# Results of the last experts scattered back to token order inside their own stage, loop unrolled over 39 tiles, empty rows laid out early

## Chip, core and metric

The kernel runs on one core of one Trainium2 chip. The metric is the device time of one execution in microseconds (us); the median of the runs counts. The engines are PE (TensorE, the matmuls), PEld (its weight loads), DVE (VectorE), ACT (ScalarE), POOL (GpSimd) and SP (SyncE, which issues DMAs).

## What is computed

Two layers over 4096 tokens of 128 numbers, each layer an attention-like part and a mixture of experts. Only the last part matters here: a router picks one of 8 experts for each token, and that expert alone is applied to it.

```python
scores = jnp.einsum('bsh,he->bse', x, wr) + br
expert_id = jnp.argmax(scores, axis=-1)
h = jnp.einsum('bsh,ehf->ebsf', x, w1) + b1[:, None, None, :]      # 128 -> 512
h = jax.nn.gelu(h, approximate=False)
y = jnp.einsum('ebsf,efh->ebsh', h, w2) + b2[:, None, None, :]     # 512 -> 128
out = jnp.einsum('ebsh,bse->bsh', y, one_hot)
# and in the caller: x = x + L1_ffn(layernorm(x))
```

## The kernel before

The program is a row of blocks with a barrier between them: attention, first experts (`moe0_block`), the state-space layer (`mamba_block`, whose last block also makes the normalised rows of the last experts), and the last experts (`moe1_block`). Tokens lie in 32 tiles of 128. `moe1_block` has three blocks.

**Routing and sorting.** DVE works out in a chain of small instructions which expert each token has, and from that a slot for each token (`slot`), so that tokens of one expert stand together and each expert begins on a new tile of 128 slots. At most 40 tiles of slots (`SORTED`) can be needed. SP fills the 40 tiles of the tensor `sorted_in` (`xs_d`) in HBM with zeros from a zeroed buffer `blank` (L1475, 5 DMAs). POOL then waits for the slots and the zeros and sends the normalised rows with 32 indirect DMAs, one for each tile of tokens, to their slots (L1557, a scatter). Beside it PE, ACT and DVE add the bias b2 to `x` (L1497, L1505, L1549).

**The experts.** A hardware loop of 5 rounds of 8 tiles. SP loads 4 tiles of sorted rows at a time (`xin`, two halves). POOL fetches for each tile the 526 KB of its expert's weights with an indirect DMA (L1600, `w`, 8 buffers), for which DVE first copies 4 row numbers out of `w_row` (L1667, `row_now`). PE turns the rows (L1608), multiplies up (L1626), and one tile later down (L1614); ACT applies Gelu (L1644); DVE empties PSUM on both sides (L1657 `xsT`, L1663 `yo`); ACT stores 4 tiles of results at a time to `sorted_out` (L1637).

**The way back.** POOL gathers the 32 tiles of results back in token order with 32 indirect DMAs (L1692), DVE adds them to `x` in two halves (L1700), and SP stores each half (L1706).

The lines below are those of the profile.

Of the kernel before, what the change touches and what calls it, by code (L numbers as in the profile page):

```python
# [21 lines left out]
P = 128  # L22
# [805 lines left out]
def moe0_block(nc, x, xT, wgate, gbias, lower4, wg, wu, wd, sel, ident, identb):  # L828
# [4 lines left out]
    with ExitStack() as ctx:  # L833
# [3 lines left out]
        with ExitStack() as rc:  # L837
# [80 lines left out]
        up_ps, silu_ready, prod_ready, hid_ready, y_ps, y_out, y_turned, added = (sem(n) for n in (  # L918
            "up_ps", "silu_ready", "prod_ready", "hid_ready", "y_ps", "y_out", "y_turned", "added"))
# [78 lines left out]
def mamba_block(nc, x, xT, skip_w, in_w, conv_w, conv_b, wdbc, wd2, wd2_b, a_log, w_d, out_w, ident, bc_d, passed, half, norm_sems, delta, rows, v, wr, br):  # L998
# [7 lines left out]
    with ExitStack() as ctx:  # L1006
# [311 lines left out]
        with ExitStack() as c4:  # L1318
# [9 lines left out]
            y_ps, added, routed, scored = (sem(n) for n in ("y_ps", "added", "routed", "scored"))  # L1328
# [4 lines left out]
            def _(pe):  # L1333
# [9 lines left out]
                def turn(q):  # L1343
                    pe.wait_ge(norm_ready, t0 + (q + 1) * G)
                    if q >= 3:
                        pe.wait_ge(evicted, q0 + q - 2)
                    for t in range(G):
                        pe.transpose(psT[:, q % 3, t * P:(t + 1) * P], rows[:, q * G + t, :], ident[:]).then_inc(turned, 1)
# [56 lines left out]
            @block.gpsimd  # L1405
            def _(pool):
                for q in range(NG):
                    pool.wait_ge(var_ready, q0 + q + 1)
                    pool.tensor_tensor(power[:, group(q)], spread[:, group(q)], half[:, 0:G], ALU.pow).then_inc(rstd_ready, 1)

            @block.scalar
# [21 lines left out]
SORTED = 40  # L1433
LOOKAHEAD = 8
# [3 lines left out]
def moe1_block(nc, x, xT, rows, v, wr, br, upper, ones, numbers, b2, ident, w_rows, xs_d, ys_d, passed, out):  # L1438
# [7 lines left out]
    with ExitStack() as ctx:  # L1446
# [4 lines left out]
        with ExitStack() as rc:  # L1451
# [9 lines left out]
            blank = rb("blank", [P, 8, E])  # L1461
# [3 lines left out]
            (steps, turned, evicted, hot_ready, counted, b2_ps, b2_added, blank_ready, blanked,  # L1465
             sorted_) = (rc.enter_context(nc.semaphore(f"r1_{n}")) for n in (
                "steps", "turned", "evicted", "hot_ready", "counted", "b2_ps", "b2_added", "blank_ready",
                "blanked", "sorted"))
# [93 lines left out]
        ROUNDS = SORTED // TR  # L1562
        w = sb("w", [P, TR, ROW1])
        row_now = sb("row_now", [P, 2, 4], I32)
        xin = sb("xin", [P, 2, 4, E])
        xsT = sb("xsT", [P, 2, P])
        hid = sb("hid", [P, 2, HC, P])
        yo = sb("yo", [P, 2, 4, E])
# [3 lines left out]

        xsT_ready, h_ps, hid_ready, y_out = two = [sem(n) for n in ("xsT_ready", "h_ps", "hid_ready", "y_out")]
        y_ps, x_ps, row_ready = sem("y_ps"), sem("x_ps"), sem("row_ready")
        experts = ctx.enter_context(ExitStack())
        block = experts.enter_context(nc.Block())

        @block.sync
        def _(sp):
            start_at_one(sp, *y_stored)  # L1580
            for z in two:
                sp.sem_inc(z, 2)
            for z in (y_ps, x_ps):
                sp.sem_inc(z, TR)
            with sp.Fori(0, ROUNDS) as r:
                for h in range(2):
                    sp.wait_ge(x_ps, TR * r + 4 * h + 4)
                    sp.dma_start(xin[:, h], xs_d[bass.ds((TR * r + 4 * h) * P, 4 * P), :].rearrange("(t p) e -> p t e", p=P)).then_inc(x_loaded[h], 16)
            for h in range(2):
                sp.wait_ge(x_loaded[h], 16 * ROUNDS)  # L1590

        @block.gpsimd
        def _(pool):
            with pool.Fori(0, ROUNDS) as r:
                for s in range(TR):
                    j = TR * r + s
                    pool.wait_ge(row_ready, 2 * r + s // 4 + 1)
                    pool.wait_ge(y_ps, j + 1)
                    pool.sem_inc(passed, 1)
                    pool.indirect_dma_start(w[:, s, :], None, w_rows[:], bass.IndirectOffsetOnAxis(ap=row_now[:, s // 4, s % 4:s % 4 + 1], axis=0)  # L1600
                                            ).then_inc(w_loaded[s], 16)

        @block.tensor
        def _(pe):
            def turn(r, s):
                pe.wait_ge(x_loaded[s // 4], 16 * r + 16)
                pe.wait_ge(xsT_ready, TR * r + s + 1)
# [243 lines left out]
```

## Time and profile before

| | us |
|---|---|
| median of 3 runs | 2208.53 (2204.36 to 2209.02) |
| the profiled execution, its time | 2209.2 |
| the profiled execution, its span | 2207.4 |
| last experts in the span, from the first instruction of the routing block (1992.99) | 214.4 |
| of it the gathers and what follows them (from 2157.35) | 50.05 |

The profiled execution is another one than the runs of the median; its time is the span and 1.8 us around it. A start in the trace is counted from the start of the span.

### The profile page before, as it was taken

The page shows a single profiled execution, that of the slowest core. Times are in us where ns is not written, and L with a number is a line of the kernel's source. Part 1 is how long each engine was busy: PE and PEld are TensorE (multiplying, and loading weights), DVE is VectorE, ACT ScalarE, POOL GpSimd, SP SyncE. Part 2 cuts the span into 40 slices and gives each one's busy share as a digit, 9 for nine tenths or more (in the row PEclk, how much of TensorE's full clock was granted, in tenths as well). Part 3 has the DMA queues.
Part 4 walks back from the last instruction along what each step waited for, and adds up shares of the span by engine and source line. Part 5 has one row for each costly group of instructions (what it writes and reads, how often), then busy time and mean ns, then how long its engine had stood idle before and what let it go on. Part 6 is the DMA issues. An engine that isn't in the chain of part 4 may idle for free. (4 is left out here: it accounts for less than half of the span.)

```text
span 2207.4 us, 52868 instructions
## 1 busy us (share of the span) xinstructions
PE 1754.3 (79%) x20198; PEld 1236.7 (56%) x20330; DVE 1504.7 (68%) x3363; ACT 1224.1 (55%) x2295; POOL 1189.5 (54%) x795
## 2 busy tenths in 40 slices
PE   3899999999999999989759997763565656565680
PEld 2688888888888888879723332321222222254680
DVE  5788888888888888861354444657999999972120
ACT  5677777777777777753412222555555555541350
POOL 4466666666666666640100000106999999945335
PEclk9899999999999999989779999787999999995795
DMA  2122222222222222236200000003444444402672
GB/s 86 47 58 60 58 60 61 56 61 59 60 60 57 60 59 59 60 101 200 82 0 0 0 0 16 0 10 124 152 153 152 154 151 156 167 11 81 215 261 81
DMA packets 214342, 181.64 MB, mean 82 GB/s; under 512 B 157528, under 2 KB 182048, under 8 KB 214112
## 3 DMA queue, kind: packets, MB, share of 16 engines
q1 hardware_dynamic: 201024, 150.62, 23.4%
q0 software_dynamic: 7808, 25.25, 3.3%
q8 instruction: 154, 2.52, 0.5%
q10 hardware_dynamic: 5280, 2.62, 0.4%
q14 instruction: 76, 0.62, 0.1%
HBM read 134.36 MB, written 44.04 MB: 81 GB/s over the span
## 5 line engine op out<-in xcount | busy, mean ns | idle before, releaser
L692 POOL TENSOR_TENSOR at_prob_l<-at_prob 128x1152 bf16<-128x1152 f32 x257 | 541.8, 2108 | 142.9 <-ACT at_prob L487 137.8
L487 ACT ACTIVATE at_prob<-at_psS 128x384 f32<-128x384 f32 x774 | 379.3, 490 | 200.3 <-PE at_psS L343 125.3
L1214 PE MATMUL ms_psY<-ms_part_y,ident 128*128 128x512 f32 x512 | 263.4, 641 | 158.9 <-DVE ms_part_y L1299 124.4
L343 PE MATMUL at_psS<-at_q,at_k 80*128 80x128 bf16 x2322 | 362.6, 220 | 0.0
L342 PE MATMUL at_psS<-at_q,at_k 128*128 128x128 bf16 x2322 | 360.4, 219 | 0.6 <-ACT at_prob L487 0.6
L565 DVE CUSTOM_DVE_ANT_0 at_seen<-at_psM,w_causal 128x384 bf16<-128x384 f32 (+3 forms) x530 | 275.6, 520 | 73.2 <-PE at_psM L354 66.2
L1259 POOL TENSOR_TENSOR ms_inject<-ms_du,ms_b_all 128x1024 f32<-128x1024 f32 x128 | 301.1, 2353 | 20.0 <-DVE xT L1292 14.1
L372 PE MATMUL at_psO<-at_vp,at_prob 128*128 128x65 bf16 x2304 | 288.3, 193 | 0.0
L374 PE MATMUL at_psO<-at_vp,at_prob_l 128*128 128x65 bf16 x2304 | 288.1, 194 | 0.0
L1230 ACT ACTIVATE ms_decay<-delta,mb_aneg 128x512 f32<-128x512 f32 x256 | 177.0, 692 | 199.4 <-DVE xT L1292 199.3
L373 PE MATMUL at_psO<-at_vp,at_prob 128*128 128x64 bf16 x2304 | 286.0, 191 | 0.0
L1214 PEld LDWEIGHTS ms_psY<-ms_part_y,ident 128*128 128x128 f32 x512 | 91.8, 197 | 329.4 <-DVE ms_part_y L1299 236.4
L354 PE MATMUL at_psM<-at_k,at_q 80*128 80x384 bf16 (+3 forms) x795 | 261.5, 329 | 11.2 <-DVE at_q L550 3.8
L372 PEld LDWEIGHTS at_psO<-at_vp,at_prob 128*128 128x128 bf16 x2304 | 219.6, 98 | 53.8
L194 POOL TENSOR_TENSOR ln_power<-ln_spread,half 128x4 f32<-128x4 f32 (+1 forms) x24 | 31.1, 1299 | 405.3 <-DVE ln_spread L129 405.2
L373 PEld LDWEIGHTS at_psO<-at_vp,at_prob 128*128 128x128 bf16 x2304 | 215.2, 98 | 54.1
L343 PEld LDWEIGHTS at_psS<-at_q,at_k 80*128 80x128 bf16 x2322 | 226.3, 97 | 8.4 <-issue 0.6
L342 PEld LDWEIGHTS at_psS<-at_q,at_k 128*128 128x128 bf16 x2322 | 222.4, 98 | 9.2 <-ACT at_prob L487 0.8
L353 PE MATMUL at_psM<-at_k,at_q 128*128 128x384 bf16 (+3 forms) x664 | 211.0, 318 | 9.0 <-DVE at_rpart L568 6.9
L374 PEld LDWEIGHTS at_psO<-at_vp,at_prob_l 128*128 128x128 bf16 x2304 | 212.8, 96 | 0.0
L568 DVE TENSOR_REDUCE at_rpart<-at_psM 128x1 f32<-128x512 f32 (+1 forms) x265 | 165.6, 625 | 54.5 <-PE at_psM L354 40.9
L1292 DVE TENSOR_TENSOR_SCAN xT<-ms_decay,xT,ms_inject 128x512 f32<-128x512 f32 x128 | 164.2, 1283 | 13.7
(240 smaller groups left out, 3943.4 us busy)
## 6 DMA issues: line engine op xcount, KB each, us to landing
ms_b_all<-bc_rows SPq DMA_DIRECT2D x64, 512.0 KB, 4.9
ms_c_all<-bc_rows SPq DMA_DIRECT2D x64, 512.0 KB, 3.7
v_by_token<-at_vs SPq DMA_DIRECT2D x33, 512.0 KB, 3.2
at_vp<-v_by_token SPq DMA_DIRECT2D x528, 32.0 KB, 2.2
heads_out<-at_outs SPq DMA_DIRECT2D x512, 32.0 KB, 1.9
xT<-heads_out SPq DMA_DIRECT2D x32, 512.0 KB, 3.3
sorted_in<-r_blank SPq DMA_DIRECT2D x5, 512.0 KB, 6.0
m_xin<-sorted_in SPq DMA_DIRECT2D x10, 256.0 KB, 6.0
```

The costliest lines, as they stand in the source:

```text
L342: pe.matmul(out, k1[:, slot, key, :], q1[:, slot, t, :], start=n == 0, stop=False, skip_group_check=True)
L343: ins = pe.matmul(out, k2[0:KAUG, slot, key, :], q2[0:KAUG, slot, t, :], start=False, stop=key < t, skip_group_check=True)
L353: pe.matmul(out, q1[:, slot, t, :], k1[:, slot, lo:hi, :], start=True, stop=False, skip_group_check=True)
L354: pe.matmul(out, q2[0:KAUG, slot, t, :], k2[0:KAUG, slot, lo:hi, :], start=False, stop=True, skip_group_check=True).then_inc(max_full, 1)
L372: pe.matmul(both, ph_, v1, start=key == 0 and idx % 4 == 0, stop=False, skip_group_check=True)
L373: pe.matmul(low, ph_, vl, start=False, stop=False, skip_group_check=True)
L374: ins = pe.matmul(both, pl, v1, start=False, stop=key == t, skip_group_check=True)
L487: act.activation(prob[:, ph % PBUFS, j * 384:(j + 1) * 384], psS[:, (3 * ph + j) % 2, 0:384], ACT.Exp, scale=HD ** -0.5).then_inc(probs, 1)
L565: dve.tensor_tensor_reduce(seen[:, ring, 0:(hi - lo) * P], scores, causal[:, (PT - hi + lo) * P:PT * P], 1.0, -3e38, ALU.add, ALU.max, row ...
L692: pool.tensor_tensor(prob_l[:, ph % PBUFS, :], prob[:, ph % PBUFS, :], prob_h[:, ph % PBUFS, :], ALU.subtract).then_inc(low_probs, 1)
L1214: ins = pe.matmul(psY[:, c, half], ident[:], part_y[:, v % 3, half], start=False, stop=n == NS - 1)
L1259: pool.tensor_tensor(inject[:, v % 2, :], du[:, b % 2, c, :], b_all[:, v // CH % 3, :], ALU.mult).then_inc(inject_ready, 1)
```

## The change

The 32 gathers at the end are gone. Instead each tile of results is sent from SBUF to its tokens' rows in HBM as soon as it is computed, by a scatter of POOL in the experts' block (`send`). For this a sorted row carries its token's number as a 129th word: POOL writes the numbers into the normalised rows in the block before (`token_no`), and DVE copies them out of each loaded `xin` (`take_ids`). Slots that no token takes have the number of a spare row behind the 4096 tokens: so `sorted_in` is now laid out by one DMA from HBM to HBM (`blank_rows`), in the block of the first experts. There are 39 tiles of slots in place of 40. The loop is written out, so `w_row` is used directly and DVE copies no row numbers. The last block loads the results in token order with 8 plain DMAs of SP, adds in 8 pieces, and ACT stores each piece.

```diff
@@ moe0_block, second block
+            wide = lambda d: d.rearrange("(p t) e -> p (t e)", p=P)
+            sp.dma_start(wide(xs_d), wide(blank_rows)).then_inc(blanked, 16)
+            sp.wait_ge(blanked, 16)
@@ mamba_block, last block
             @block.gpsimd
             def _(pool):
+                pool.tensor_copy(rows[:, :, E].bitcast(I32), token_no).then_inc(numbered, 1)
                 for q in range(NG):
...
-                        act.activation(rows[:, n, :], x[:, n, :], ACT.Identity, bias=shift[:, n:n + 1], scale=power[:, n:n + 1]).then_inc(norm_ready, 1)
+                        act.activation(rows[:, n, 0:E], x[:, n, :], ACT.Identity, bias=shift[:, n:n + 1], scale=power[:, n:n + 1]).then_inc(norm_ready, 1)
@@ moe1_block, routing and sorting
-SORTED = 40
-LOOKAHEAD = 8
+SORTED = 39
+LOOKAHEAD = 9
-            @block.sync
-            def _(sp):
-                sp.wait_ge(blank_ready, 1)
-                for k in range(SORTED // 8):
-                    sp.dma_start(xs_d[k * 8 * P:(k + 1) * 8 * P].rearrange("(t p) e -> p t e", p=P), blank[:]).then_inc(blanked, 16)
-                sp.wait_ge(blanked, 16 * (SORTED // 8))
...
-                dve.memset(blank[:], 0.0).then_inc(blank_ready, 1)
...
                 pool.wait_ge(hot_ready, 3)
-                pool.wait_ge(blanked, 16 * (SORTED // 8))
@@ moe1_block, the experts
+            for f, h, n in FOURS:
+                if f >= 8:
+                    sp.wait_ge(x_ps, f - 4)
+                    sp.wait_ge(ids_ready, f // 4 - 1)
+                sp.dma_start(xin[:, h, 0:n], xs_d[f * P:(f + n) * P, :].rearrange("(t p) e -> p t e", p=P)).then_inc(x_loaded[h], 16)
...
+            def fetch(j):
+                if j >= TR:
+                    pool.wait_ge(y_ps, j - TR + 1)
+                pool.indirect_dma_start(w[:, j % TR, :], None, w_rows[:], bass.IndirectOffsetOnAxis(ap=w_row[:, j:j + 1], axis=0)
+                                        ).then_inc(w_loaded[j % TR], 16)
+
+            def send(j):
+                pool.wait_ge(y_out, j + 1)
+                pool.indirect_dma_start(ys_d[:], bass.IndirectOffsetOnAxis(ap=ids[:, j:j + 1], axis=0), yo[:, j % TR, :],
+                                        None).then_inc(y_stored[j // 4 % 2], 16)
+
+            for j in range(TR):
+                fetch(j)
+            for j in range(SORTED):
+                if j + TR < SORTED:
+                    fetch(j + TR)
+                send(j)
...
+            def take_ids(f, h, n):
+                dve.tensor_copy(ids[:, f:f + n], xin[:, h, 0:n, E].bitcast(I32)).then_inc(ids_ready, 1)
+
+            def take_y(j):
+                dve.wait_ge(y_ps, j + 1)
+                if j >= TR:
+                    dve.wait_ge(y_stored[j // 4 % 2], 64 * (j // TR))
+                dve.tensor_copy(yo[:, j % TR, :], psY[:, j % 2, 0:E]).then_inc(y_out, 1)
@@ moe1_block, the way back
-                for k in range(TILES):
-                    pool.indirect_dma_start(rows[:, k, :], None, ys_d[:], bass.IndirectOffsetOnAxis(ap=slot[:, k:k + 1], axis=0)
-                                            ).then_inc(fetched[k // 16], 16)
...
+                for q in range(TILES // 4):
+                    sp.dma_start(back[:, 4 * q:4 * q + 4, :], by_tile(ys_d, q)).then_inc(fetched[q], 16)
...
+                for q in range(TILES // 4):
+                    dve.wait_ge(fetched[q], 16)
+                    xt = x[:, 4 * q:4 * q + 4, :]
+                    dve.tensor_tensor(xt, xt, back[:, 4 * q:4 * q + 4, :], ALU.add).then_inc(added, 1)
...
+                for q in range(TILES // 4):
+                    act.wait_ge(added, q + 1)
+                    act.dma_start(by_tile(out, q), x[:, 4 * q:4 * q + 4, :]).then_inc(stored, 16)
```

What PE, ACT and DVE do for a tile of the experts is otherwise the same, in the same order.

POOL's instructions of the last two blocks before: the scatters of the sort, then the body of the experts' loop (its first fetches; `m_w` are the weight buffers, `m_row_now` the row numbers), in which each fetch waits for DVE's row numbers and for the tile that frees its buffer.

```order
L1557 DMA sorted_in<-delta,m_slot 5120x128 [waits r1_blanked,r1_hot_ready]
L1557 DMA sorted_in<-delta,m_slot 5120x128 x31
L1451 UNCONDITIONAL_BRANCH [waits r1_sorted]
L1592 UNCONDITIONAL_BRANCH [waits barrier_Pool_Activation_PE_DVE_SP_gather]
L1594 UNCONDITIONAL_BRANCH
L1594 ISA
L1598 ISA [waits m1_row_ready]
L1600 DMA m_w<-in_w_rows,m_row_now 128x1028 [waits m1_y_ps]
L1598 REGISTER_ALU [waits m1_row_ready]
L1600 DMA m_w<-in_w_rows,m_row_now 128x1028 [waits m1_y_ps]
```

The same place of POOL now: the sort waits for the slots alone, and in the experts' block 8 fetches stand ahead, then fetch and send by turns.

```order
L1545 UNCONDITIONAL_BRANCH [waits barrier_Pool_Activation_PE_DVE_SP_gather]
L1549 DMA sorted_in<-delta,m_slot 4992x129 [waits r1_hot_ready]
L1549 DMA sorted_in<-delta,m_slot 4992x129 x31
L1456 UNCONDITIONAL_BRANCH [waits r1_sorted]
L1579 UNCONDITIONAL_BRANCH [waits barrier_Pool_Activation_PE_DVE_SP_gather]
L1584 DMA m_w<-in_w_rows,m_w_row 128x1028 x8
L1584 DMA m_w<-in_w_rows,m_w_row 128x1028 [waits m1_y_ps]
L1589 DMA expert_out<-m_yo,m_ids 9088x128 [waits m1_y_out]
L1584 DMA m_w<-in_w_rows,m_w_row 128x1028 [waits m1_y_ps]
L1589 DMA expert_out<-m_yo,m_ids 9088x128 [waits m1_y_out]
```

Behind what stood there alone, POOL now has a second indirect DMA for each tile; the 32 gathers that followed in a block of their own are gone.

SP's instructions of the last three blocks before, from the zero rows to the stores:

```order
L1471 UNCONDITIONAL_BRANCH [waits barrier_Pool_Activation_PE_DVE_SP_release]
L1475 DMA sorted_in<-r_blank 128x8x128 [waits r1_blank_ready]
L1475 DMA sorted_in<-r_blank 128x8x128 x4
L1451 UNCONDITIONAL_BRANCH [waits r1_blanked]
L1578 UNCONDITIONAL_BRANCH [waits barrier_Pool_Activation_PE_DVE_SP_release]
...
L1683 UNCONDITIONAL_BRANCH [waits m1_x_loaded1,m1_x_loaded0]
L1702 UNCONDITIONAL_BRANCH [waits barrier_Pool_Activation_PE_DVE_SP_release]
L1706 DMA out<-x 128x16x128 [waits f1_added] x2
L1684 UNCONDITIONAL_BRANCH [waits f1_stored]
```

And SP's now, from the experts' block to the end:

```order
L1569 UNCONDITIONAL_BRANCH [waits barrier_Pool_Activation_PE_DVE_SP_release]
L1575 DMA m_xin<-sorted_in 128x4x129 x2
L1575 DMA m_xin<-sorted_in 128x4x129 [waits m1_ids_ready,m1_x_ps] x7
L1575 DMA m_xin<-sorted_in 128x3x129 [waits m1_ids_ready,m1_x_ps]
L1676 UNCONDITIONAL_BRANCH [waits m1_x_loaded1,m1_x_loaded0]
L1683 UNCONDITIONAL_BRANCH [waits barrier_Pool_Activation_PE_DVE_SP_release]
L1686 DMA xT<-expert_out 128x4x128 x8
L1677 UNCONDITIONAL_BRANCH
```

The zero rows are gone from it (their DMA stands in the first experts' block), its last block loads instead of storing, and the stores stand on ACT.

## Rows read from the trace of the kernel before

**Rows 1.** The page: the span, and the chain that ended last, by line.

```profile
span 2207.4 us, 52868 instructions
POOL delta L1692 1%; DMA delta<-sorted_out,m_slot 0%; DVE x L1700 0%; POOLq L1684 0%; PEldq L1684 0%
```

**Rows 2.** Groups by line in 1900:2208: busy, mean of one, idle before.

```profile
L1600 POOL DMA_INDIRECT m_w<-in_w_rows,m_row_now x40 | 37.5, 938 | 56.5 <-DVE m_row_now L1667 39.0 <-issue 11.8 <-SPq L1584 5.6
L1692 POOL DMA_INDIRECT delta<-sorted_out,m_slot x32 | 31.2, 976 | 26.9 <-PEq L1684 17.5 <-issue 9.4
```

**Rows 3.** Timeline, routing and sorting: start, duration, engine, line.

```profile
1992.99 0.91 DVE L1510 MEMSET r_blank<- 128x1024 f32 x1 [0.56 <-PEq L1318]
1993.93 5.78 SPq L1475 DMA_DIRECT2D sorted_in<-r_blank  x5
2002.81 0.18 DVE L1539 CAST m_slot<-r_place 128x32 int32<-128x32 f32 x1
2005.53 1.21 POOL L1557 DMA_INDIRECT sorted_in<-delta,m_slot  x1 [20.40 <-SPq L1451]
2044.93 0.96 POOL L1557 DMA_INDIRECT sorted_in<-delta,m_slot  x1 [0.30 <-issue]
```

**Rows 4.** Timeline, first tiles of the experts.

```profile
2050.31 0.24 DVE L1667 COPY m_row_now<-m_w_row 128x4 int32<-128x4 int32 x2 [28.39 <-PEq L1451]
2051.51 0.99 POOL L1600 DMA_INDIRECT m_w<-in_w_rows,m_row_now  x1 [5.62 <-SPq L1584]
2057.36 2.05 PE L1626 MATMUL m_psH<-m_xsT,m_w 128*128 128x128 f32 x8 [2.74 <-DMA m_w<-in_w_rows,m_row_now]
2062.00 2.08 PE L1614 MATMUL m_psY<-m_w,m_hid 128*128 128x128 f32 x8 [0.67 <-ACT m_hid L1644]
2066.79 1.06 PE L1626 MATMUL m_psH<-m_xsT,m_w 128*128 128x128 f32 x8
2068.69 1.06 PE L1626 MATMUL m_psH<-m_xsT,m_w 128*128 128x128 f32 x8
```

**Rows 5.** Timeline, end of the experts and the way back.

```profile
2157.35 0.95 POOL L1692 DMA_INDIRECT delta<-sorted_out,m_slot  x1 [17.49 <-PEq L1684]
2179.83 1.98 POOL L1692 DMA_INDIRECT delta<-sorted_out,m_slot  x1 [0.30 <-issue]
2197.09 0.94 POOL L1692 DMA_INDIRECT delta<-sorted_out,m_slot  x1 [0.30 <-issue]
2178.71 2.29 DVE L1700 TENSOR_TENSOR x<-x,delta 128x2048 f32<-128x2048 f32 x1 [25.69 <-DMA delta<-sorted_out,m_slot]
2181.03 21.30 SPq L1706 DMA_DIRECT2D out<-x  x2
2199.63 2.29 DVE L1700 TENSOR_TENSOR x<-x,delta 128x2048 f32<-128x2048 f32 x1 [18.63 <-DMA delta<-sorted_out,m_slot]
```

**Rows 6.** DMA issues in 1900:2208: KB each, us to landing.

```profile
m_xin<-sorted_in SPq DMA_DIRECT2D x10, 256.0 KB, 6.0
out<-x SPq DMA_DIRECT2D x2, 1024.0 KB, 5.3
m_w<-in_w_rows,m_row_now POOLq DMA_INDIRECT x40, 6.3
sorted_in<-delta,m_slot POOLq DMA_INDIRECT x32, 2.2
```

**Rows 7.** Stretches: length, PE, PEld, DVE, ACT, POOL busy, clock, DMA share, GB/s.

```profile
1155.00:1210.00 55.00, 53.53 (x127) 20.15 (x125) 23.21 (x35) 13.91 (x21) 0.00 (x0) 1.00 0.00 0
1650.00:1705.00 55.00, 33.92 (x66) 11.33 (x64) 52.71 (x50) 29.06 (x42) 53.68 (x35) 0.97 0.47 156
2008.00:2045.00 37.00, 13.19 (x56) 9.98 (x53) 3.86 (x6) 2.35 (x4) 27.85 (x31) 0.50 0.15 52
2115.00:2120.00 5.00, 2.92 (x22) 2.29 (x21) 1.15 (x5) 2.56 (x6) 3.74 (x4) 1.00 0.90 284
2204.00:2205.00 1.00, 0.00 (x0) 0.00 (x0) 0.00 (x0) 0.00 (x0) 0.00 (x0) 0.50 1.02 290
```

More of the change, by code:

```diff
@@ L1430, with moe1_block @@
 NUMBERS = [(0, 256), (256, 288), (288, 336), (336, 337)]
-SORTED = 40
-LOOKAHEAD = 8
+SORTED = 39
+LOOKAHEAD = 9
 ROW1 = 1028
-def moe1_block(nc, x, xT, rows, v, wr, br, upper, ones, numbers, b2, ident, w_rows, xs_d, ys_d, passed, out):
+def moe1_block(nc, x, xT, rows, v, wr, br, upper, ones, numbers, b2, ident, w_rows, xs_d, ys_d, back, out):
     NE, HC = 8, 4
@@ L1589, in _ @@
             for h in range(2):
-                sp.wait_ge(x_loaded[h], 16 * ROUNDS)
+                sp.wait_ge(x_loaded[h], 16 * len(FOURS[h::2]))
         @block.gpsimd
         def _(pool):
[L1594 to L1601, printed above, removed]
+            def fetch(j):
[3 more added lines that the diff above has]
+                                        ).then_inc(w_loaded[j % TR], 16)
@@ new lines, in send @@
+            def send(j):
[8 more added lines that the diff above has]
+                send(j)
+            for h in range(2):
+                pool.wait_ge(y_stored[h], 16 * sum(n for _, k, n in FOURS if k == h))
@@ new lines, in down @@
+            def down(j):
+                pe.wait_ge(hid_ready, j + 1)
+                if j >= 2:
+                    pe.wait_ge(y_out, j - 1)
+                for c in range(HC):
+                    ins = pe.matmul(psY[:, j % 2, 0:E], hid[:, j % 2, c, :], w[:, j % TR, 512 + c * E:512 + (c + 1) * E], start=c == 0, stop=c == HC - 1)
+                ins.then_inc(y_ps, 1)
+            turn(0)
+            for j in range(SORTED):
+                if j + 1 < SORTED:
+                    turn(j + 1)
+                up(j)
+                if j:
+                    down(j - 1)
@@ L1633, in _ @@
+            down(SORTED - 1)
         @block.scalar
         def _(act):
-            def store(r, h):
-                act.wait_ge(y_out, TR * r + 4 * h + 6)
-                act.dma_start(ys_d[bass.ds((TR * r + 4 * h) * P, 4 * P), :].rearrange("(t p) e -> p t e", p=P), yo[:, h]).then_inc(y_stored[h], 16)
-            with act.Fori(0, ROUNDS) as r:
-                for s in range(TR):
-                    act.wait_ge(h_ps, TR * r + s + 3)
-                    act.wait_ge(y_ps, TR * r + s + 7)
-                    for c in range(HC):
-                        ins = act.activation(hid[:, s % 2, c, :], psH[:, s % 2, c * P:(c + 1) * P], ACT.Gelu, bias=w[:, s, 1024 + c:1025 + c])
-                    ins.then_inc(hid_ready, 1)
-                    if s == 5:
-                        store(r, 0)
-                store(r, 1)
@@ L1649, in _ @@
[L1649 to L1650 removed]
+            for j in range(SORTED):
+                act.wait_ge(h_ps, j + 1)
+                if j >= 2:
+                    act.wait_ge(y_ps, j - 1)
+                for c in range(HC):
+                    ins = act.activation(hid[:, j % 2, c, :], psH[:, j % 2, c * P:(c + 1) * P], ACT.Gelu, bias=w[:, j % TR, 1024 + c:1025 + c])
+                ins.then_inc(hid_ready, 1)
         @block.vector
         def _(dve):
[L1654 to L1657 removed]
@@ L1683, in moe1_block @@
+            for j in range(SORTED):
+                if j % 4 == 0:
+                    dve.wait_ge(x_loaded[j // 4 % 2], 16 * (j // 8 + 1))
+                    take_ids(*FOURS[j // 4])
+                if j + 1 < SORTED:
+                    take_x(j + 1)
+                if j:
+                    take_y(j - 1)
+            take_y(SORTED - 1)
         experts.close()
         with ExitStack() as fc:
-            fetched = [fc.enter_context(nc.semaphore(f"f1_fetched{q}")) for q in range(2)]
+            fetched = [fc.enter_context(nc.semaphore(f"f1_fetched{q}")) for q in range(TILES // 4)]
@@ L1695, in _ @@
+            @block.sync
+            def _(sp):
+                for q in range(TILES // 4):
+                    sp.dma_start(back[:, 4 * q:4 * q + 4, :], by_tile(ys_d, q)).then_inc(fetched[q], 16)
             @block.vector
             def _(dve):
-                for q in range(2):
-                    dve.wait_ge(fetched[q], 256)
-                    xt = x[:, 16 * q:16 * q + 16, :]
-                    dve.tensor_tensor(xt, xt, rows[:, 16 * q:16 * q + 16, :], ALU.add).then_inc(added, 1)
-            @block.sync
```

141 lines of the change are left out of this document (53 added, 88 removed).

## Prediction

> **What bounds the kernel now.** I read the page first, then the timeline from 1990 to the end, then the groups by line and the DMA issues of the last 308 us, and last the stretches with clock and DMA share. The page says that the chain that ended last is made of POOL's gathers L1692 [rows 1]. That chain is short (1% a step), so it has to be read as a place: everything before the last experts is left as it is, and the change can only move what stands behind the first instruction of the routing block at 1992.99 [rows 3].
>
> From there the timeline has four pieces. *Routing*: a chain of DVE instructions gives the slots at 2002.81 + 0.18 = 2002.99, but POOL's first scatter starts at 2005.53, and what it waited for is SP's block, the zero rows: 5 DMAs issued in 5.78 us, begun only when the memset of 0.91 us was done [rows 3]. *Sorting*: 32 scatters, the first at 2005.53, the last at 2044.93, so 39.40 / 31 = 1.27 us each, with nothing beside them that lasts as long [rows 3]. *Experts*: from 2051.51 to the gathers at 2157.35 [rows 4, 5], 105.8 us. *Way back*: 32 gathers, 39.74 / 31 = 1.28 us each, an add of 2.29 us, a store; from 2157.35 to the end of the span 50.05 us [rows 1, 5]. So POOL's issue of indirect DMAs is what ends last in two of the four pieces, some 80 us.
>
> In the experts' piece it isn't yet. PE starts its up-multiplications of successive tiles at 2066.79 and 2068.69, a cadence of 1.90 us [rows 4]. POOL needs 0.938 us for a fetch and 0.30 us between two [rows 2, 5], 1.24 us a tile, and stands idle 56.5 us before its 40 fetches [rows 2].
>
> **The sum.** It is made against the profiled execution (span 2207.4, time 2209.2), which is 0.7 us above the median of the runs.
>
> *Start of the sort.* The memset goes, so the slots come 0.91 us sooner, at 2002.08, and the zeros are no longer waited for: at best the first scatter moves from 2005.53 to 2002.1, 3.4 us. Against it: a semaphore has to arrive (0.1 or 0.2 us), and DVE's work on tables in SBUF now runs beside the first scatters. What that costs shows at another place: a gather that DVE's add of 2.29 us overlapped took 1.98 us in place of 0.94 [rows 5], 1.04 more. Bounds for the loss are 0.1 and 0.2 + 1.04; I take 0.5, because those instructions are short. **−2.9.** The Trainium skill, "GPSIMD Engine Reference", section "Key points", says that GpSimd shares its SBUF interfaces with VectorE and collides with instructions of two SBUF inputs; the add is one, and the trace agrees with its 1.98 us; it would put this loss nearer the upper bound.
>
> The new layout of the empty rows costs nothing where it stands: in the first experts' stage a stretch of 55 us has PE busy 53.53 us and a DMA share of 0.00 [rows 7], SP has no other work there, and 2.6 MB at the 290 GB/s of a store [rows 7] is 9 us of a stage of several such stretches. If the cover were gone it would cost these 9 us. Nor does POOL's copy of 32 token numbers in the block before: POOL is ahead of the first variance there by the time that PE needs for its first output. The one load more (16 KB of token numbers) joins a list of loads.
>
> *Sort.* 32 scatters again, of 516 bytes a row in place of 512. POOL's 1.27 us stays; the DMAs are used at a share of 0.15 in it [rows 7]. **0.**
>
> *Start of the experts.* From the last scatter's start (2044.93) to the first instruction of the new block (DVE, 2050.31) it is 5.38 us, but POOL's first fetch starts at 2051.51, since it waits for the row numbers and for SP's counting of semaphores [rows 3, 4]. Both waits are gone: **−1.2** (bounds 0 and −1.2). The first fetch is then at 2051.51 − 2.9 − 1.2 = 2047.4; call it F.
>
> *Experts.* POOL has to issue 39 fetches and 39 sends. A send is priced as the sort's scatter, 1.27 us, a fetch 1.24. The first 8 fetches run free. The ninth waits for the first tile's last down-multiplication, in the trace at 2062.00 + 2.08 = 2064.08, 12.6 us behind the first fetch [rows 4]; nothing in that stretch changes. From F + 12.7 POOL has 31 fetches and 39 sends: 31 × 1.24 + 39 × 1.27 = 88.0 us, which means 2.51 us a tile, more than PE's 1.90. So POOL becomes the bound of this piece, and PE, ACT and DVE hide behind it. Is anything else later? The pair moves 526 KB of weights and two times 66 KB in 2.51 us, 262 GB/s, where 284 GB/s went by in a stretch with PE at full clock and POOL issuing [rows 7]; a fetch landed in 6.3 us in the crowd [rows 6] and has 17 us. Rows of x land in 6.0 us [rows 6] and have 4 tiles, 10 us. DVE waits for a buffer of results until four sends have landed; these are sent 5 to 8 tiles ahead, 12 us or more, against 2.2 us of landing [rows 6]. A late tile would hold up PE, but not POOL, whose send of a tile stands 8 fetches behind that tile's own fetch. At the end 8 sends follow without fetches. The last send starts at F + 12.7 + 88.0 − 1.27 = F + 99.4; its tile, fetched at F + 88.0, is ready some 6.3 + 4 us later (the weights, two sets of matmuls of 1.06 us, Gelu, copies), 1 us ahead of it. So the last send is at 2146.8.
>
> *Switch.* As behind the sort's last scatter, 5.38 us: 2152.2.
>
> *Way back.* 8 loads and 8 stores of 262 KB, 4.19 MB together. A store of 512-byte rows runs at 290 GB/s with the DMA engines full [rows 7]; the 1.05 MB of `out` land 5.3 us after issue [rows 6], 3.6 us of it data, so 1.7 around it. If loads and stores share the same full engines: 14.5 + 1.7 us, and 0.6 for the add of the last piece (2.29 / 4): 16.8 us. The other bound is loads of 7.2 us that run beside the stores, 7.2 + 1.7 + 0.6 + two pieces of 0.9: 11.3. I take 16.8, because a stretch of mixed traffic at share 1.0 or so never carried twice the bytes. By the formula of the Trainium skill, "DMA: Bandwidth & Descriptors", section "Anatomy of one DMA" (2.0 us and bytes at 436 GB/s), the same bytes would be an estimate of 11.6 us, and the sum 5 us lower; the 290 GB/s of rows of 512 bytes speak against it here.
>
> The span ends at 2152.2 + 16.8 = 2169.0, where it ended at 2207.4: **−38.4 us**, of them 33.3 in the way back. The median goes from 2208.53 to 2170.1; I say **2170**.
>
> **Rivals.** *The last block at the low bound* (loads and stores side by side): 2152.2 + 11.3, so 2164.6. For it: reads and writes go in different directions. Against: the share counts an engine as busy either way.
>
> *The rows of 516 bytes are slow.* A load of 4 tiles that lands in 12 us in place of 6.0 is 2 us later than its 10 us; 8 such loads, +16, and 2186. Against: it needs a doubling, and at 0.15 of the DMAs in the sort there is room. [...]
>
> *POOL slows down when fetches and sends alternate*: its 0.938 and 0.96 us come from uniform rows, and each send's wait or DVE's copies beside it may add. At 0.25 us more on 70 of them: +17.5, and 2187.6. Against: 40 fetches beside the same two copies of DVE a tile took 938 ns on average [rows 2].
>
> *Slower than before: PE's clock drops.* PE now has gaps in each tile. At 1.2 GHz (0.50 in the rows) a tile costs 2.05 + 2.08 and a turn, 4.6 us [rows 4]; 38 of them make the experts 175 + 12.7 against F + 99.4, and the kernel 2258. It decides from 3.5 us a tile on (38.4 us over 38 tiles added to 2.51). Against: with PE busy 2.92 of 5 us, and 33.92 of 55, the granted clock was 1.00 and 0.97 [rows 7], and here it would be busy some 2.4 of 2.51.
>
> **Numbers.** The forecast with its small bounds (2166 to 2176) 0.68; last block at the low bound 0.10; slow rows 0.07; slower POOL 0.12; clock 0.03. The range is 2161 to 2188: it takes in all but the clock and a worse POOL. A measurement of this kernel tells from no change what is over 0.2%, some 4.4 us. Only the clock ends slower; no case lies within: faster 0.96, same 0.01, slower 0.03.
>
> **What would show it.** POOL's first scatter near 2002.5; its first fetch 5.4 us behind the last scatter; in the experts fetch and send by turns, 0.3 us apart, with no waits after the ninth fetch, and PE waiting for weights at clock 1.00; the last send 99 us behind the first fetch; first load of the last block 5.4 us behind it, the last store's landing 17 us on. Wrong would be: POOL waiting for `m_yo`, PE waiting for `m_xin`, gaps over 0.4 us between POOL's DMAs, a last block over 20 us.

## The result, and the profile after

The changed kernel takes 2174.25 us (median of 4 runs, 2172.3 to 2178.93), the one before 2207.31 us (4 runs beside it): a ratio of 0.9855, 95% interval 0.9835 to 0.9875, so the gain is clear of the noise. The forecast was 2170 us. The page of the profiled execution (time 2172.3 us) begins so:

```profile
span 2170.3 us, 52661 instructions
```

The timeline of the changed kernel from the routing block to the end answers to [rows 3 to 5]: start, duration, engine, line, operation, and in brackets the idle time before it and what ended it.

```profile
1990.14 0.27 DVE L1505 MEMSET r_first_of<- 128x256 f32 x1 [0.40 <-PEq L1321]
1999.06 0.18 DVE L1533 CAST m_slot<-r_place 128x32 int32<-128x32 f32 x1
1999.61 1.42 POOL L1549 DMA_INDIRECT sorted_in<-delta,m_slot  x1 [17.16 <-DVEq L1534]
2039.20 0.96 POOL L1549 DMA_INDIRECT sorted_in<-delta,m_slot  x1 [0.30 <-issue]
2044.56 0.92 SPq L1575 DMA_DIRECT2D m_xin<-sorted_in  x2
2045.31 0.99 POOL L1584 DMA_INDIRECT m_w<-in_w_rows,m_w_row  x1 [5.15 <-POOLq L1456]
2056.55 0.94 POOL L1584 DMA_INDIRECT m_w<-in_w_rows,m_w_row  x1 [1.54 <-PE m_psY L1624]
2133.19 0.95 POOL L1584 DMA_INDIRECT m_w<-in_w_rows,m_w_row  x1 [0.31 <-issue]
2141.87 0.29 DVE L1661 COPY m_yo<-m_psY 128x128 f32<-128x128 f32 x1 [1.15 <-PE m_psY L1624]
2144.61 0.96 POOL L1589 DMA_INDIRECT expert_out<-m_yo,m_ids  x1 [0.30 <-issue]
2153.74 5.67 SPq L1686 DMA_DIRECT2D xT<-expert_out  x8
2165.63 0.69 DVE L1693 TENSOR_TENSOR x<-x,xT 128x512 f32<-128x512 f32 x1 [0.82 <-DMA xT<-expert_out]
```

The first row is where the last routing block begins, 2.85 us earlier than in [rows 3]. That is not shown to be the change's doing: the seven programs of this study that have the changed kernel's instructions ahead of this point, itself among them, reach it between 1990.14 and 1995.20 us, and the kernel before, at 1992.99, lies within. So everything below is counted from that instruction: from there to the end of its span the kernel before takes 214.4 us (2207.4 − 1992.99) and the changed one 180.2 (2170.3 − 1990.14), 34.2 less.

The rows show where POOL waits and where it doesn't. From the second scatter on there are 0.30 us between two, and so there are between all DMAs from the ninth fetch at 2056.55 to the last send at 2144.61. The last result was copied at 2141.87, so POOL is not waiting for it. The hole in the table is behind the last send: 9.13 us from its start to SP's first load, and once it is issued no engine computes. The groups by line of 2040 to 2148 say how POOL and the others share the experts:

```profile
L1615 PE MATMUL m_psH<-m_xsT,m_w 128*128 128x128 f32 x312 | 44.9, 289 | 11.9 <-DMA m_w<-in_w_rows,m_w_row 10.2 <-issue 1.6
L1589 POOL DMA_INDIRECT expert_out<-m_yo,m_ids x39 | 38.4, 985 | 11.9 <-issue 8.5 <-DVE m_yo L1661 3.4
L1584 POOL DMA_INDIRECT m_w<-in_w_rows,m_w_row x39 | 37.2, 953 | 18.0 <-issue 7.6 <-PE m_psY L1624 5.2 <-POOLq L1456 5.2
L1661 DVE COPY m_yo<-m_psY 128x128 f32<-128x128 f32 x39 | 11.3, 291 | 70.6 <-PE m_psY L1624 40.5 <-DMA expert_out<-m_yo,m_ids 30.0
```

A fetch costs 0.953 us and a send 0.985, with 0.30 us behind each: 2.54 us a tile. POOL's 3.4 us "for DVE m_yo" are eleven of the usual 0.3 us, and its 5.2 for PE are such gaps too but for 1.5 us at the ninth fetch; PE waits 10.2 us for weights, and DVE 30.0 us for sends to land. In the stretches (length, busy time of PE, PEld, DVE, ACT and POOL, granted clock, DMA share, GB/s) one sees the first tiles, the 70 DMAs, the hole and the way back:

```profile
2045.00:2057.00 12.00, 7.37 (x35) 6.58 (x36) 1.34 (x6) 3.13 (x9) 8.02 (x9) 0.54 0.92 312
2057.00:2146.00 89.00, 74.88 (x630) 70.64 (x628) 18.17 (x82) 42.18 (x148) 67.54 (x70) 0.99 0.76 247
2146.00:2154.00 8.00, 0.00 (x0) 0.00 (x0) 0.00 (x0) 0.00 (x0) 0.00 (x0) 0.50 0.02 8
2154.00:2170.00 16.00, 0.00 (x0) 0.00 (x0) 5.54 (x8) 0.00 (x0) 0.00 (x0) 0.50 0.90 262
```

What fills the hole is seen only at the line that ends the block. Here are two instructions of L1676, the end of the experts' block, and one of L1456, the end of the block with the sort (engine's queue, operation, count, duration in ns as least, median and most, first and last start):

```profile
L1676 POOLq DRAIN  x1: 6412/6412/6412, 2147.1 to 2147.1; - x1
L1676 SPq EVENT_SEMAPHORE  x1: 17/17/17, 2153.7 to 2153.7; - x1
```

```profile
L1456 POOLq DRAIN  x1: 2670/2670/2670, 2041.7 to 2041.7; - x1
```

At the end of a block each engine drains, and then all meet. POOL's drain takes 2.67 us behind the sort's 32 scatters and 6.41 us here, and SP and all others stand until it is done. In the last block, where POOL issues nothing, its drain takes 46 ns:

```profile
L1677 POOLq DRAIN  x1: 46/46/46, 2153.7 to 2153.7; - x1
```

### The profile page after: what moved, and what is told of

Read it like the earlier page. It is cut to its first block and busy times, and to the rows that moved or that the text cites. A ratio compares the mean times of both kernels' runs of the same rounds, so it can differ in the third digit from the quotient of the medians.

```text
span 2170.3 us, 52661 instructions
## 1 busy us (share of the span) xinstructions
PE 1755.6 (81%) x20313; PEld 1231.6 (57%) x20313; DVE 1503.8 (69%) x3364; ACT 1217.6 (56%) x2287; POOL 1196.3 (55%) x802
## 5 line engine op out<-in xcount | busy, mean ns | idle before, releaser
L353 PE MATMUL at_psM<-at_k,at_q 128*128 128x384 bf16 (+3 forms) x795 | 260.2, 327 | 12.8 <-DVE at_rpart L568 6.8
```

The source lines that it names most:

```text
L353: pe.matmul(out, q1[:, slot, t, :], k1[:, slot, lo:hi, :], start=True, stop=False, skip_group_check=True)
```

## The experiments

Theory A is that POOL's drain at the end of a block grows with the indirect DMAs that POOL issued in the block, and that this is the switch's excess. The experiments test it, then each other reason of the prediction, and at the end what is left once the reasons hold. The table gives starts and spans in us; "first load or gather" is that of the way back, and the last column counts from the start of routing to the end of the span.

| kernel | start of routing | last scatter | first fetch | last send | first load or gather | span | start to end |
|---|---|---|---|---|---|---|---|
| before | 1992.99 | 2044.93 | 2051.51 | – | 2157.35 | 2207.4 | 214.4 |
| changed | 1990.14 | 2039.20 | 2045.31 | 2144.61 | 2153.74 | 2170.3 | 180.2 |
| e1_one_block | 1995.20 | 2044.26 | 2050.39 | 2149.80 | 2152.11 | 2168.2 | 173.0 |
| e4_no_refetch | 1992.45 | 2041.50 | 2047.60 | 2130.81 | 2137.40 | 2153.8 | 161.4 |
| e5_blank_late | 1993.41 | 2043.45 | 2049.59 | 2148.88 | 2158.00 | 2174.5 | 181.1 |
| e2_ring16 | 1993.20 | 2042.33 | 2048.47 | 2147.51 | 2156.63 | 2173.0 | 179.8 |
| e3_gather_back | 1993.72 | 2042.79 | 2048.96 | – | 2134.44 | 2184.4 | 190.7 |
| e7_no_barriers | 1992.00 | 2041.13 | 2042.39 | 2142.99 | 2145.30 | 2161.9 | 169.9 |
| e8_sync_fetch | 1991.98 | 2041.10 | – | 2124.22 | 2126.53 | 2143.0 | 151.0 |

**The way back without a block's end ahead of it.**

```diff
             for h in range(2):
                 sp.wait_ge(x_loaded[h], 16 * len(FOURS[h::2]))
+            for h in range(2):
+                sp.wait_ge(y_stored[h], 16 * sum(n for _, k, n in FOURS if k == h))
+            for q in range(TILES // 4):
+                sp.dma_start(back[:, 4 * q:4 * q + 4, :], by_tile(ys_d, q)).then_inc(fetched[q], 16)
...
-        experts.close()
-        with ExitStack() as fc:
```

> The way back is put into the experts' block: SyncE waits for the sends itself and then loads the tiles, so no end of a block stands between the last send and the first load. Theory A (the 3.75 us that the switch took over the forecast are GpSimd's own clean-up ahead of the barrier, 6.41 us in the changed kernel, 2.67 us after the 32 scatters of the sort): the last send stays at the sort's end + 105.4 us, the first load comes when the last send has landed, 2.2 to 2.5 us after its issue and not 9.13 us after it, the clean-up then lies under the way back of 16.6 us, and the kernel takes 2167.5 us, 6.7 us less than the changed one. Rival (the loads must wait for something else that the sends leave behind, such as writes still in flight): the first load is issued early but lands late, at 9 us plus 2.8 us after the last send as now, and the time stays at 2174 us.

Measured: 2169.8 us (5 runs, 2164.44 to 2171.5), ratio to before 0.9823 (0.981 to 0.9837). Two rows of its timeline, and the end of its block:

```profile
2149.80 0.96 POOL L1596 DMA_INDIRECT expert_out<-m_yo,m_ids  x1 [0.30 <-issue]
2152.11 4.82 SPq L1584 DMA_DIRECT2D xT<-expert_out  x8
```

```profile
L1691 POOLq DRAIN  x1: 6412/6412/6412, 2152.3 to 2152.3; - x1
```

The first load stands 2.31 us behind the last send, where it stood 9.13 behind it, and the rest takes 16.1 us (16.56 in the changed kernel). The drain is still there, 6412 ns long, but under the way back. From the start of routing the kernel takes 7.2 us less; the median is 4.5 us less. In the profiled run routing began 5.06 us later than in the changed kernel's (1995.20 against 1990.14), which hides most of the gain there; where it began in the others is not known. The rival falls: the data could be read as soon as the sends had landed.

**Fewer indirect DMAs in the block.**

```diff
             for j in range(SORTED):
-                if j + TR < SORTED:
-                    fetch(j + TR)
                 send(j)
...
-                pe.wait_ge(w_loaded[j % TR], 16 * (j // TR + 1))
+                pe.wait_ge(w_loaded[j % TR], 16)
```

> The 31 fetches of weights inside the loop are left out (from the ninth tile on the weights of an earlier tile are used again, so the output is another one): GpSimd issues 8 fetches and 39 sends in the block, 47 in place of 78. Pace: a tile costs GpSimd 1.27 us, so the tiles go at TensorE's pace of about 1.9 us, against 2.55 us; the last send comes at the ninth tile's time plus 39 x 1.9 = some 24 us earlier than in the changed kernel, and the kernel takes 2147 to 2150 us; were TensorE not the next bound but VectorE or ScalarE, the pace would be over 2.0 us. The clean-up at the end of the block, by theory A (0.082 us for each indirect transfer of the block: 2.67 / 32 and 6.41 / 78): 3.9 us. By a rival, that it goes with the scatters or with the block's end alone: 6.4 us as now, or 3.2 us if only the 39 sends count. By another, that it goes by the bytes moved: about a third of 6.4 us, 1.9 us.

Measured: 2155.91 us (1 run), and these rows, the last three sends and the end of the block:

```profile
2127.53 0.96 POOL L1589 DMA_INDIRECT expert_out<-m_yo,m_ids  x1 [0.94 <-DVE m_yo L1659]
2129.37 0.96 POOL L1589 DMA_INDIRECT expert_out<-m_yo,m_ids  x1 [0.88 <-DVE m_yo L1659]
2130.81 0.96 POOL L1589 DMA_INDIRECT expert_out<-m_yo,m_ids  x1 [0.48 <-DVE m_yo L1659]
```

```profile
L1674 POOLq DRAIN  x1: 3881/3881/3881, 2133.3 to 2133.3; - x1
```

Now POOL waits for each result, 0.94 us but for the last two, and a tile takes 0.94 + 0.96 = 1.90 us, TensorE's pace. The drain is 3.88 us, where the count of all indirect DMAs gives 3.9, the count of sends 3.2, no dependence 6.4 and the bytes 1.9. The time was expected some 6 us too low: 39 tiles at 0.65 us less is 25 us, but the last 8 tiles have no fetch in the changed kernel either (1.27 us each), so only 88.1 − 38 × 1.90 = 15.9 us could go, and 16.1 did (83.2 us from the first fetch to the last send, in place of 99.3).

Together with two runs below, POOL's drain is: 46 ns in the last block of the changed kernel, which has no indirect DMA; 2.670 us behind 32; 3.881 behind 47; 5.860 behind 71; 6.412 behind 78; 9.045 behind 110. That is a straight line: (9.045 − 2.670) / 78 = 0.0817 us each. All of them move 128 rows, of 512, 516 or 4112 bytes, so the length of the rows is not in it; whether it goes by DMAs or by their rows, no run tells. Nor does it go by the length of the block: the block of the second run below (e8) lasts some 135 us and its drain 5.860 us, the experts' block of the changed kernel lasts 103 us and has 6.412.

In all of these every DMA had landed before the drain began. Four other drains don't lie on the line, and there POOL had not waited for that: those of the 40 fetches and the 32 gathers in the kernel before, and the same two in e3 below. Here is the first, with the end of ACT, which was last in that block since it waited for its last store:

```profile
L1683 POOLq DRAIN  x1: 10502/10502/10502, 2137.1 to 2137.1; - x1
L1683 ACTq DRAIN  x1: 14/14/14, 2156.4 to 2156.4; - x1
```

POOL's drain begins while POOL still issues, and ends at 2147.6, 1.7 us after the last fetch has landed (issued at 2138.93, landed 7.0 us later). The others, of 17.864, 8.874 and 17.791 us, also begin early and end 1.4 to 1.7 us after the last landing. So the 0.0817 us is shown only for a drain that begins when all DMAs have landed; how the two parts add up otherwise stays open.

**The blank rows laid out late.**

```diff
+            @block.sync
+            def _(sp):
+                wide = lambda d: d.rearrange("(p t) e -> p (t e)", p=P)
+                sp.dma_start(wide(xs_d), wide(blank_rows)).then_inc(blanked, 16)
+                sp.wait_ge(blanked, 16)
...
                 pool.wait_ge(hot_ready, 3)
+                pool.wait_ge(blanked, 16)
```

> The early layout of the blank rows (HBM to HBM, one transfer, 9.6 us from issue to landing) is moved from the first experts' stage to the start of the last routing block, with the scatters of the sort behind it. Routing's slots are ready 9.1 us after its first instruction, so the transfer, issued a little before that first instruction, lands within 0.5 us of them. Theory (the early layout bought next to nothing; it was hidden either way): +0.0 to +0.6 us against the changed kernel, 2174.3 to 2174.9 us. Rival (beside the end of the stage before, or split in fewer engines, it lands later, or the scatters' start waits for more than the landing): over +2 us.

Measured: 2175.19 us (4 runs, 2174.27 to 2176.54), ratio to before 0.9854 (0.9839 to 0.9869).

```profile
1993.28 0.56 SPq L1474 DMA_DIRECT2D sorted_in<-in_blank_rows  x1
2004.00 1.21 POOL L1554 DMA_INDIRECT sorted_in<-delta,m_slot  x1 [18.28 <-SPq L1453]
```

The transfer lands 9.8 us behind its issue, and the first scatter starts 10.6 us behind the start of routing, where it was 9.5: 1.1 us, and 0.9 at the end. That is more than the 0.0 to 0.6 us expected, and less than the rival's 2. Of the 3.1 us by which the first scatter came sooner (12.54 us behind the start of routing before, 9.47 now), 2.0 are the memset's and the five issues' going; that the layout was early is worth the other 1.1.

**Room for sixteen results.**

```diff
-        yo = sb("yo", [P, TR, E])
+        yo = sb("yo", [P, 16, E])
...
-                if j >= TR:
-                    dve.wait_ge(y_stored[j // 4 % 2], 64 * (j // TR))
+                if j >= 16:
+                    dve.wait_ge(y_stored[j // 4 % 2], 64 * (j // TR - 1))
```

> The tile in SBUF for the experts' results has 16 places in place of 8, so VectorE need not wait for a send to land before it copies a result (30.0 us of such waits in the changed kernel, up to 5.65 us each). Theory (GpSimd's two transfers per tile set the pace, 88.1 us for 70 of them without a gap over 0.31 us, and the waits of VectorE are its slack): the waits go, the pace stays 2.55 us, and the time stays within 0.5 us of the changed kernel, 2174.3 us. Rival (the waits reach GpSimd through late results or late releases of the weights): 2 to 5 us faster.

Measured: 2174.57 us (4 runs, 2171.61 to 2175.42), ratio to before 0.9849 (0.9834 to 0.9864). In the waits of 2040 to 2150 (who, for whom: us in total, times, longest) the 30 us are no longer there; DVE spends them waiting for PE:

```profile
DVE m_yo L1661 <- PE m_psY L1624: 70.0, 39, 2.9
```

From the start of routing it takes 179.8 us against 180.2. Thirty microseconds of waits were worth nothing, since POOL was the bound.

**The scatter undone, the rest kept.** The loop stays written out over 39 tiles and the blank rows early; ACT stores the results in sorted order, and a last block gathers them, adds and stores in two halves.

```diff
-                send(j)
...
+                if j >= 5 and j % 4 == 1:
+                    store(j // 4 - 1)
...
+                for k in range(TILES):
+                    pool.indirect_dma_start(back[:, k, :], None, ys_d[0:SORTED * P, :], bass.IndirectOffsetOnAxis(ap=slot[:, k:k + 1], axis=0)
+                                            ).then_inc(fetched[k // 16], 16)
```

> The scatter of the results alone is undone: the loop stays unrolled over 39 tiles and the blank rows are laid out early, but ScalarE stores the results four tiles at a time in sorted order, and a last block gathers them back with 32 indirect loads on GpSimd, adds and stores in two halves, as before the change. Counted from the first instruction of the last routing block, the kernel before takes 214.4 us to its end and the changed one 180.2. Theory (two indirect transfers per tile set the pace of 2.55 us in the changed kernel; with one the tiles go at TensorE's 1.90 us, as in the run without refetches, whose last result came 138 us after that instruction; then 3 to 4 us of store and switch, then the way back of before, 50 us): 191 to 193 us, some 2186 us in all, 12 us slower than the changed kernel. So of the 34 us some 22 would be the loop's and the start's, and only 12 the scatter's. Rival (the loop of before lost nothing by being a loop; all of the gain is the way back): 210 to 212 us, some 2205 us.

Measured: 2185.89 us (4 runs, 2183.98 to 2186.26), ratio to before 0.9891 (0.9875 to 0.9906).

```profile
L1678 POOLq DRAIN  x1: 8874/8874/8874, 2116.3 to 2116.3; - x1
2116.50 0.94 POOL L1584 DMA_INDIRECT m_w<-in_w_rows,m_w_row  x1 [0.96 <-PE m_psY L1616]
2130.92 0.29 DVE L1663 COPY m_yo<-m_psY 128x128 f32<-128x128 f32 x1 [1.15 <-PE m_psY L1616]
2134.44 0.95 POOL L1687 DMA_INDIRECT xT<-expert_out,m_slot  x1 [17.00 <-PEq L1679]
```

POOL waits 0.96 us for PE at each fetch, so the tiles go at 1.90 us; the experts take 85.5 us from the first fetch to the first gather (2134.44 − 2048.96), where they took 105.8 before and 108.4 with the scatter. The way back is 50.0 us again. From the start of routing it is 190.7 us: 23.7 of the 34.2 us come from the loop written out, the 40th tile left out and the start, and 10.5 from the scatter with the way back that it allows. What made the old loop slow, no run takes apart; its rows show POOL waiting 39.0 us for DVE's row numbers [rows 2], which no longer exist.

**No block's end at all.** Routing and sort join the block too (their PSUM tiles share banks with the experts').

```diff
-            block = rc.enter_context(nc.Block())
...
+            sp.wait_ge(sorted_, 16 * TILES)
             for f, h, n in FOURS:
...
+            pool.wait_ge(hot_ready, 3)
+            for k in range(TILES):
+                pool.indirect_dma_start(xs_d[:], bass.IndirectOffsetOnAxis(ap=slot[:, k:k + 1], axis=0), rows[:, k, :],
+                                        None).then_inc(sorted_, 16)
+            pool.wait_ge(hot_ready, 4)
             for j in range(TR):
                 fetch(j)
```

> On top of the version with the way back in the experts' block, routing and sort are put into that block too, so that no end of a block stands between the last scatter and the first fetch either. Theory A (the clean-up at a block's end costs GpSimd 0.08 us for each indirect transfer of the block, 2.67 us after 32 of them, and all engines wait for it): the first weight fetch comes 1.3 us after the last scatter and not 6.1 us, the load of the sorted rows 2.5 us after it and not 5.4; the end comes 4 to 5 us earlier than with one merge alone, at 168 to 169 us from the first instruction of routing where that one has 173.0 and the changed kernel 180.2; 2162 to 2165 us in all. Rival (the first tile waits for the rows' load, which is slowed by fetches that run beside it): 1 to 2 us of it is left, 2168 us.

Measured: 2162.68 us (5 runs, 2161.28 to 2167.34), ratio to before 0.9792 (0.9778 to 0.9805).

```profile
2041.13 0.96 POOL L1510 DMA_INDIRECT sorted_in<-delta,m_slot  x1 [0.30 <-issue]
2042.39 0.99 POOL L1517 DMA_INDIRECT m_w<-in_w_rows,m_w_row  x1 [0.30 <-issue]
2043.43 73.13 SPq L1498 DMA_DIRECT2D m_xin<-sorted_in  x10
2047.88 0.66 PE L1562 MATMUL m_psX<-ident,m_xin 128*128 128x128 f32 x2 [28.22 <-DMA m_xin<-sorted_in]
2054.75 0.94 POOL L1517 DMA_INDIRECT m_w<-in_w_rows,m_w_row  x1 [2.63 <-PE m_psY L1579]
2142.99 0.96 POOL L1522 DMA_INDIRECT expert_out<-m_yo,m_ids  x1 [0.31 <-issue]
```

The first fetch stands 1.26 us behind the last scatter in place of 6.11. Of these 4.85 us 3.7 are left at the ninth fetch and at the last send, both counted from the last scatter (the send against e1's), and 3.1 at the end (169.9 against 173.0, where 168 to 169 was expected; the way back took 16.6 us and not 16.1). The first tile now waits for the sorted rows. SP issues their load 2.30 us behind the last scatter (5.36 in the changed kernel), but it lands beside the fetches: PE turns the first tile 4.45 us behind that issue, where it took 2.74 in the changed kernel. A part of the rival is true, 1.7 us of the 3.06 that the load was issued sooner. The next run bears it out: its first fetches are over by then, and PE turns the first tile 2.93 us behind the load's issue (2043.39 to 2046.32).

**The weights by plain transfers of SP.** This is done on top of the last run. POOL keeps only the scatters and sends, and SP fetches the first eight tiles' weights while the sort runs.

```diff
+            def fetch(j):
+                if j >= TR:
+                    sp.wait_ge(y_ps, j - TR + 1)
+                row = sp.value_load(w_row[0:1, j:j + 1], min_val=0, max_val=7 * P)
+                sp.dma_start(w[:, j % TR, :], w_rows[bass.ds(row, P), :]).then_inc(w_loaded[j % TR], 16)
...
-                pool.indirect_dma_start(w[:, j % TR, :], None, w_rows[:], bass.IndirectOffsetOnAxis(ap=w_row[:, j:j + 1], axis=0)
-                                        ).then_inc(w_loaded[j % TR], 16)
```

> On top of the version without barriers, the weights of a tile are no longer fetched by an indirect transfer of GpSimd: SyncE loads the expert's first row number into a register and issues a plain transfer of 128 rows from there, for the first eight tiles while the sort runs. GpSimd is left with one send per tile, 1.27 us. Theory (GpSimd's issue of two transfers per tile is what sets 2.55 us per tile): the pace falls to TensorE's 1.90 us, the first tile needs only the sorted rows, the last send comes 85 us after the last scatter, and the end 152 to 155 us from the first instruction of routing, 2146 to 2150 us in all, 25 us less than the changed kernel. Rival (a plain transfer of this size, 526 KB, or the register load costs SyncE more than 1.9 us a tile, or the weights land late): the pace is SyncE's, 2.2 us or more, and the time 2158 us or over.

Measured: 2144.99 us (5 runs, 2144.31 to 2147.32), ratio to before 0.971 (0.9697 to 0.9723). It beats both kernels: 64 us less than before in the same runs (2209.2 us), 29 less than the changed one, and 17.7 less than the last run. SP's line with the fetches, the end of the block, and the stretch with the tiles:

```profile
L1497 SPq FUSED_REGOPS  x39: 42/42/48, 2004.0 to 2109.6; - x39
L1497 SPq MOVE m_w<-in_w_rows x39: 29/29/42, 2004.1 to 2109.6; - x39
L1497 SPq DMA_DIRECT2D m_w<-in_w_rows x39: 337/338/737, 2004.2 to 2109.7; - x39
DMA to landing us min/median/max: 4.5/5.4/8.5
```

```profile
L1688 POOLq DRAIN  x1: 5860/5860/5860, 2126.7 to 2126.7; - x1
```

```profile
2055.00:2125.00 70.00, 68.28 (x610) 67.89 (x609) 18.15 (x80) 41.19 (x144) 35.74 (x38) 1.00 0.85 296
```

SP issues 514 KB (the profile counts 1024 bytes a KB; these are the 526 KB of the weights) in 0.34 us; POOL's issue of the same 128 rows costs 0.95 + 0.30. PE is busy 68.28 of 70 us, so the bound has passed to it, and 296 GB/s go by without a wait for weights. The last send is 83.1 us behind the last scatter (105.4 in the changed kernel), and 151.0 us from the start of routing beat even the 152 to 155 expected. Of the 18.9 us that it wins on the last run, 16 are the pace (first send to last send takes 71.1 us, there 87.0) and 2.8 the first send, which comes sooner behind the last scatter.

## Why the prediction was right or wrong, step by step

Each step by its difference from the start of routing, as the forecast's own numbers give it (2169.0 − 1992.99 = 176.0 us to the end; measured 180.2).

- *What bounds:* right. POOL's issue was the bound of the sort and became that of the experts, and the tiles stood at 1.90 us of PE behind it (e4, e3, e8).
- *Start of the sort, −2.9:* right: 2.88. The last scatter was forecast 49.04 us from the start of routing and came at 49.06. The loss of 0.5 us against the best case of 3.4 is there, but is split otherwise than said. Most is the time from the slots to the first scatter, 0.37 us (1999.24 to 1999.61), where 0.1 or 0.2 was allowed; that scatter, beside DVE's tables, takes 1.42 us, but it took 1.21 in [rows 3] too, so the tables cost 0.2 and not up to 1.04. That the empty rows cost nothing early is not measured apart: e5, without them there, begins routing at 1993.41, within the range of the others.
- *Start of the experts, −1.2:* right in kind, too large. From the last scatter to the first fetch it went from 6.58 to 6.11 us, 0.47 less. 5.38 us was the time at which another engine starts; SP does so (2044.56 is 5.36), but POOL's first fetch comes 0.75 us later, with nothing to wait for. All other runs with this block's end show 6.10 to 6.17.
- *Experts, F + 99.4:* the last send came at F + 99.3, by luck: two errors of 1.4 us cancel. The ninth fetch came at F + 11.2 in place of 12.7: PE's first multiplication with weights started 5.0 us behind the first fetch, where it stood 5.85 behind it in [rows 4], and 4.15 us later came the first down-multiplication (4.64 in [rows 4]), which took 1.81 us, not 2.08; the 70 DMAs took 88.06 us to the last send's start, where 86.7 was forecast, as a send in the loop takes 0.985 us and the sort's scatter 0.958, and a fetch 0.953 where it took 0.938. The waits ran otherwise than said: sends landed in 4.2 us (up to 5.2) and not 2.2, and DVE, which the step let keep 5 to 8 tiles of room, did wait for them, 30.0 us in all. It was costless: e2 takes these waits away and gains 0.4 us. The last result was there 2.4 us ahead of its send.
- *Switch, 5.38:* **this is the step that failed**, 9.13 us, +3.75. It was priced by the sort's block end, as if a block's end had one price. That end has a part that grows: 0.0817 us for each indirect DMA of POOL in the block, and the change puts 78 into the experts' block, 46 more than the sort has: 46 × 0.0817 = 3.76. The rows of before hardly gave it away: the sort's drain alone, 2.67 us, does not part what grows from what is fixed, and at the end of the experts ACT was last, waiting for its store, with POOL's drain of 10.50 us beside it. e1 takes the drain off the path: the switch falls by 6.8 us and the whole from the start of routing by 7.2.
- *Way back, 16.8:* right, 16.56. Loads and stores share full engines: share 0.90 at 262 GB/s in its stretch. By the formula of the Trainium skill, "DMA: Bandwidth & Descriptors", section "Anatomy of one DMA" (2.0 us and bytes at 436 GB/s, a fit for one DMA of GpSimd, where these are sixteen of SP and ACT), it would have been an estimate of 11.6 us; the measurement decides for the rate in the rows.
- *The whole:* these are +0.7 at the last send, +3.75 and −0.2, so 4.2 us too low. In the profiled execution 2.85 us of this were hidden by an early start of routing, whose cause this study leaves open; the median is 4.25 us above the forecast. That is inside the narrow range of 2166 to 2176, but no term or rival of the forecast held the longer switch, so that the range had room for it is luck.
- *Rivals:* slow rows of 516 bytes are out: a load of 258 KB (4 tiles) lands in 4.1 us, where one of 512-byte rows took 6.0 [rows 6], and PE waits for such a load only at the first tile. The low bound of the last block is out by its 16.56 us. POOL slower by alternating is there, but at 0.03 us a send and 0.015 a fetch, and not 0.25 a DMA. The clock stayed at 0.99.

```profile
m_xin<-sorted_in SPq DMA_DIRECT2D x9, 258.0 KB, 4.1
```

One reading of the forecast needs correcting, though its sum was right: it put 33.3 of the gain into the way back and let the experts stay as long as they were. e3 shows that the loop written out over 39 tiles, without the scatter, cuts the experts from 105.8 to 85.5 us. The scatter spends that: it saves 33.5 us of gathers and puts 23 us of sends and drain back into the experts (108.4 against 85.5), and is worth 10.5.

## What to carry to other kernels

Before merging an operation into a loop, price it against the loop's own next bound, not against the loop as it is: here one POOL DMA a tile fitted under PE and the second did not, and the fetch, which could be a plain transfer of SP, was the wrong one to leave on POOL. A block's end is not one number: read each engine's drain there, and if POOL has issued indirect DMAs, let the next stage wait on their semaphores in the same block. Compare stages from a common instruction near the change, since here what lies ahead of it moved by 5 us between executions.

## What the runs showed of the hardware

- GpSimd's drain at a block's end, when its indirect DMAs had landed, took 0.0817 us for each of them in the block: 0.046, 2.670, 3.881, 5.860, 6.412 and 9.045 us behind 0, 32, 47, 71, 78 and 110 of them. In the changed kernel the last send, issued at 2144.61, had landed 2.2 us later, before the drain began at 2147.1. Where GpSimd had not waited for them, the drain ended 1.4 to 1.7 us after the last landing.
- An indirect DMA of 128 rows occupied GpSimd for 0.94 to 0.99 us and 0.30 us between two, whether a row had 512 or 4112 bytes. A plain one of the same 514 KB, with its row number from a register, occupied SyncE for 0.34 us, and 0.07 for two register instructions; both landed in 5.4 us.
- From GpSimd's last indirect DMA of a block to SyncE's first DMA of the next it took 2.5 us until the drain began, the drain, and 0.2 us (5.36 behind the sort, 9.13 behind the experts). GpSimd's own first DMA came 0.75 us behind SyncE's.
